# A six-layer decoder block in one kernel: the second batch one layer behind the first, and PSUM handed out bank by bank

## The chip, the cores and the metric

The kernel runs on one core of one Trainium2 chip. The metric is the device time of one execution in microseconds; the median of three runs of the kernel before is 465.75 (465.73 to 467.76). The core has five engines with a queue each, in the order in which the program issues: TensorE (PE in the profile; PEld is its weight load), VectorE (DVE), ScalarE (ACT), GpSimd (POOL) and SyncE (SP, which here only issues DMAs). An engine that waits for a semaphore holds up all that stands behind it in its own queue. Matmuls write to PSUM, which this kernel uses as eight banks of 512 float32 numbers a partition.

## The reference

Two batches of 512 tokens with 128 features go through six layers, each with a layer norm in front and a residual add behind:

```python
x = x + _L0_attn_ref(_layernorm(x), ...)                # one head of 128, softmax over 512 keys
x = x + _L0_xattn_ref(_layernorm(x), ctx_1024, mask, ...)   # 16 heads of 8 over 77 context keys
x = x + _L0_ffn_ref(_layernorm(x), Wg, W1, b1, W2, b2)  # 8 experts of 128-256-128, top 2 of a router
x = x + _L1_attn_ref(_layernorm(x), Wq, Wk, Wv, Wg)     # retention: 16 heads, decay mask, sum of |qk|
x = x + _L1_xattn_ref(_layernorm(x), ctx_1024, ctx_1024, _lenS2, ...)  # 16 heads, 77 past + 512 new keys
x = x + _L1_ffn_ref(_layernorm(x), W1, b1, ...)         # 512 hidden features, a sine in between
```

The kernel numbers the layers 0 to 5. All six are computed in float32, with scores of the small heads from pairs of float16 (a high and a low part).

## The kernel before

Everything stays in SBUF; weights come in seven chunks at the start (the last one later). The work is cut in **units** (layer, batch). For each unit there are three generators per engine: `begin` (norm, transposes, projections), `bulk` (the attention or the experts themselves) and `end` (the way back to the residual). The four engines PE, DVE, ACT (and POOL, SP, by hand) each run the same sequence of units. `weave` says what stands beside what: while the bulk of one unit is issued, its side stream is the `end` of the unit before and the `begin` of the unit after, so (0,0), (0,1), (1,0), (1,1), (2,0), ... follow each other, both batches finish a layer before either starts the bulk of the next, and the table `ORDER` says after how many steps of the main stream how many steps of the side stream are issued, on each engine apart. Nothing is scheduled at run time.

What the prediction follows, batch 0 first:

- *Start.* POOL clears `kbd` and `vst` (L1626 to 1628), then computes the reciprocal deviation of the norm (L1615, L1616). SP loads the first batch, weight chunk 0, then the second batch.
- *Layer 0.* Four score tiles of 128x512 (L711), maximum on DVE (L1225), exponential on ACT (L1537), transposes (L717), evacuated in turn by DVE (L1230) and ACT, one sum (L725), projection (L432), residual (L939).
- *Context keys.* Once for both batches, PE stacks the 77 keys of the four head groups (L443, L444), and DVE writes them block by block into the widened `kbd` (L957, four instructions of 32 partitions a batch). POOL's zeros stand between the blocks.
- *Layer 1.* Per slot j (four slots a batch, four groups of heads in each): a tile of scores for the maximum (L498) and the maximum itself (DVE L973) for four token blocks, a transpose of the maxima (L483), the shift of the queries (DVE L985), the scores as two tiles of two banks (L509), two exponentials of 77x1024 (ACT L1392), and the sum over values (L529). Maxima run two slots ahead. At the end come transposes (L863, L870), division (L1299, L1300), projection and residual (L939).
- *Layer 2.* Router logits (L432), fourteen small DVE operations (L1086 to L1108), a transpose of the scores (L623). Then per expert: one broadcast tile of its scores (L761), two hidden tiles (L766), ReLU on ACT (L1559), the product with the scores on DVE (L1255), and sixteen matmuls into the sum (L745).
- *Layer 3.* Per head group: near scores (L785) masked on DVE (L1270) with absolute value on ACT (L1573); far scores (L789 to L791), absolute value by ACT (L1578) and DVE (L1277) in turn; `far_sums` (L802) and `near_sums` (L815, L818) of slot j-1 add up denominators and near outputs in one bank, which ACT evacuates (`PT`, L1369).
- *Layers 4 and 5.* Cached attention like layer 1 with 589 keys (L500, L973, L509, L529), and the last feed-forward.

PSUM is split in two tiles of two banks (`pair0`, `pair1`) and four of one (`one0` to `one3`); `claim` takes the next buffer of a ring and makes PE wait until its last user drained it. Layer 1 uses (2, 3) for its maxima and (4, 5) for sums; the experts use five buffers, of which two are pairs used for one bank only.

Of the kernel before, what the change touches and what calls it, by code (L numbers as in the profile page):

```python
# [27 lines left out]
F16 = mybir.dt.float16  # L28
# [7 lines left out]
NC = S // 128  # L36
# [44 lines left out]
def offsets(pairs):  # L81
    at, out = 0, {}
    for name, n in pairs:
# [20 lines left out]
    ("dve", "open"): (0, 1, 0, 0, 2, 2),  # L104
    ("dve", 0, 0): (0, 1, 2, 0, 0, 2),
    ("dve", 0, 1): (3, 0, 0, 0, 0, 3, 0, 0, 1, 1),
    ("dve", 1, 0): (4, 0, 0, 0, 1, 0, 0, 1, 0, 0, 0, 2, 1),
    ("dve", 1, 1): (0, 0, 0, 3, 2, 1, 1, 0, 5),
    ("dve", 2, 0): (1, 1, 0, 0, 2, 1, 1, 1, 0, 1, 0, 3, 0, 1),
    ("dve", 2, 1): (0, 0, 1, 2, 1, 1, 1, 1, 0, 0, 2, 3, 0, 0, 1, 1),  # L110
    ("dve", 3, 0): (1, 1, 1, 0, 0, 2, 1, 1, 1, 0, 3, 0, 1, 3, 1),
    ("dve", 3, 1): (0, 0, 0, 0, 3, 2, 2, 1, 4, 0, 6, 1, 1, 2, 2, 3),
    ("dve", 4, 0): (0, 0, 1, 2, 0, 2, 1, 1, 1, 1, 1, 0, 0, 0, 3, 1, 0, 2, 2),
    ("dve", 4, 1): (
        0, 0, 0, 0, 0, 0, 0, 0, 0, 0, 0, 0, 0, 1, 1, 0, 3, 0, 1, 0, 1, 0, 1, 1, 0, 0, 0, 0, 0, 0, 0, 1, 0,
        0, 0, 0, 3, 0, 0, 0, 1),
# [1703 lines left out]
```

## Time and profile before

| | |
|---|---|
| median of three runs | 465.75 us |
| profiled execution | 468.72 us |
| its span | 466.6 us |
| PE busy | 392.0 us (84%) |
| DVE, ACT, POOL busy | 297.9, 237.4, 42.1 us |
| mean granted clock of TensorE | 0.945 |

All rows come from the profiled execution. It took 3.0 us longer than the median and 2.1 us longer than its span. Busy is the share of time in which an engine executes; PEclk is the clock granted to TensorE, 1.00 for 2.4 GHz and 0.50 for 1.2 GHz, averaged over the stretch. A row of the timeline gives start, duration, engine, line, tile written <- tiles read, and in brackets how long the engine idled before it and what released it. One transpose or matmul in float32 counts as one or two records (the `xN` at the end).

### The profile page before, as it was taken

Reading aid. Unit: us, or ns where it says so; the run is one execution under the profiler, and the core shown is the slowest. Engines: PE = TensorE matmul, PEld = TensorE weight load, DVE = VectorE, ACT = ScalarE, POOL = GpSimd, SP = SyncE. Lnnn points to the kernel's source line nnn. Section 1 sums busy time; section 2 is a strip of 40 time slices with the busy share of each in tenths; the row PEclk is TensorE's granted clock in tenths of the full one; section 3 lists DMA queues with packets and bytes.
Section 4 is the critical chain, followed back from the end, with each engine's and each line's share of the span. In section 5 each row is a group of like instructions: output and inputs, shape, how many; then the busy total and the mean of one; then the engine's idle time right before and its main releaser. Section 6 shows DMA issues by size and latency. Waiting matters only on the chain.

```text
span 466.6 us, 7318 instructions
## 1 busy us (share of the span) xinstructions
PE 392.0 (84%) x2796; PEld 206.8 (44%) x2796; DVE 297.9 (64%) x696; ACT 237.4 (51%) x344; POOL 42.1 (9%) x51
## 2 busy tenths in 40 slices
PE   2979578877999999889875887778999999999756
PEld 1566232434767666656553443412333233422326
DVE  4366634553694552557459559689779999825745
ACT  1414237442434335354763472554775665588745
POOL 7702200010000100000001200102000000010020
PEclk9999859976999999989999799989999999999959
DMA  7700000000000001200100010000000000000001
GB/s 257 302 2 0 0 1 1 1 0 1 1 1 0 1 1 40 86 1 1 36 14 1 1 35 10 4 1 0 13 13 11 4 9 1 0 1 1 2 0 45
DMA packets 6823, 10.53 MB, mean 23 GB/s; under 512 B 1515, under 2 KB 5765, under 8 KB 6405
## 3 DMA queue, kind: packets, MB, share of 16 engines
q1 hardware_dynamic: 6789, 10.07, 6.3%
q8 instruction: 22, 0.36, 0.3%
q14 instruction: 12, 0.10, 0.1%
HBM read 7.45 MB, written 0.52 MB: 17 GB/s over the span
## 4 chain that ended last, share of the span: by engine, by line
PE 38%; DVE 13%; ACT 6%; issue 4%; POOL 0%; DVEq 0%; ACTq 0%
PE one L529 8%; PE pair L509 6%; DVE Mn L973 5%; PE one L500 4%; PE one L802 3%; PE one L427 2%; DVE big L1270 2%; ACT PT L1369 2%; PE one L815 2%; PE one L432 2%; PE one L498 1%; PE one L443 1%; PE one L818 1%; PE one L745 1%; PE one L785 1%
## 5 line engine op out<-in xcount | busy, mean ns | idle before, releaser
L1392 ACT ACTIVATE big<-pair 128x1024 f32<-128x1024 f32 (+1 forms) x96 | 95.3, 1021 | 48.1 <-PE pair L509 47.4
L973 DVE TENSOR_REDUCE Mn<-one 128x1 f32<-128x512 f32 x128 | 80.7, 682 | 11.9 <-PE one L500 11.8
L529 PE MATMUL one<-big,vst 128*32 128x512 f32 (+1 forms) x384 | 53.5, 633 | 1.6 <-ACT PT L1369 1.6
L500 PE MATMUL one<-kw,qst 128*128 128x512 f16 x128 | 42.9, 384 | 7.9 <-DVE Mn L973 7.2
L509 PE MATMUL pair<-qst,kw 128*128 128x512 f16 x128 | 37.3, 381 | 1.0 <-DVE qst L985 0.6
L1573 ACT ACTIVATE big<-big 128x512 f32<-128x512 f32 x32 | 20.2, 630 | 35.3 <-DVE big L1270 32.3
L745 PEld LDWEIGHTS one<-params,big 128*128 128x128 f32 x256 | 30.6, 192 | 4.1 <-issue 3.8
L1270 DVE TENSOR_TENSOR big<-one,params 128x512 f32<-128x512 f32 x32 | 21.7, 684 | 16.6 <-PE one L785 16.3
L745 PE MATMUL one<-params,big 128*128 128x128 f32 x256 | 31.3, 275 | 0.0
L427 PE MATMUL one<-xnT,params 128*128 128x512 f32 x48 | 27.8, 699 | 1.6 <-ACT xnT L1369 1.6
L1615 POOL TENSOR_SCALAR veps<-mv 128x4 f32<-128x4 f32 x12 | 3.2, 264 | 271.2 <-DVE mv L923 271.2
L500 PEld LDWEIGHTS one<-kw,qst 128*128 128x128 f16 x128 | 12.3, 97 | 34.3 <-DVE Mn L973 21.4
L498 PE MATMUL one<-kbd,qst 128*128 128x308 f16 x64 | 19.8, 328 | 6.6 <-DVE Mx L973 5.3
L1255 DVE TENSOR_TENSOR big<-pair,big 128x512 f32<-128x512 f32 x20 | 13.5, 689 | 16.2 <-ACT big L1559 15.7
L498 PEld LDWEIGHTS one<-kbd,qst 128*128 128x128 f16 x64 | 6.5, 101 | 38.7 <-issue 12.3
L509 PE MATMUL pair<-qst,kbd 128*77 128x512 f16 x64 | 21.1, 417 | 0.6 <-DVE qst L985 0.6
L766 PE MATMUL one<-xnT,params 128*128 128x512 f32 x42 | 20.8, 597 | 0.5 <-DVE X L939 0.5
L973 DVE TENSOR_REDUCE Mx<-one 128x4 f16<-128x308 f32 x32 | 14.3, 481 | 10.7 <-PE one L498 10.1
L1559 ACT ACTIVATE big<-one,params 128x512 f32<-128x512 f32 x21 | 14.3, 687 | 11.8 <-PE one L766 11.7
L509 PEld LDWEIGHTS pair<-qst,kw 128*128 128x128 f16 x128 | 11.7, 98 | 16.5 <-ACT big L1392 4.2
L1369 ACT ACTIVATE PT<-one 128x512 f32<-128x512 f32 x26 | 15.2, 587 | 6.7 <-PE one L818 3.4
L930 DVE TENSOR_SCALAR xn<-X,mv,rstd 128x128 f32<-128x128 f32 x48 | 14.3, 360 | 5.6 <-POOL rstd L1616 5.5
(271 smaller groups left out, 716.1 us busy)
## 6 DMA issues: line engine op xcount, KB each, us to landing
kw<-kst SPq DMA_DIRECT2D x64, 32.0 KB, 1.9
params<-par_dram SPq DMA_DIRECT2D x1, 1408.0 KB, 13.4
params<-par_dram SPq DMA_DIRECT2D x1, 1116.0 KB, 9.0
params<-par_dram SPq DMA_DIRECT2D x1, 1024.0 KB, 10.8
params<-par_dram SPq DMA_DIRECT2D x1, 904.0 KB, 4.6
halves<-half_dram SPq DMA_DIRECT2D x1, 800.0 KB, 6.9
params<-par_dram SPq DMA_DIRECT2D x1, 526.0 KB, 14.0
X<-x_dram SPq DMA_DIRECT2D x2, 256.0 KB, 3.6
```

The source lines that it names most:

```text
L427: pe.matmul(t.ap[:, 0:n], w, xnT[:, b] if rhs is None else rhs, start=True, stop=True).then_inc(t.filled, 1)
L498: pe.matmul(t.ap[:, 0:G * KC], q, kbd[:, b, s], start=True, stop=True).then_inc(t.filled, 1)
L500: pe.matmul(t.ap, q, kw[:, j % KR, g], start=True, stop=True).then_inc(t.filled, 1)
L509: mm = pe.matmul(t.wide[0:nk, i], keys, qst[:, b, s], start=True, stop=True)
L529: mm = pe.matmul(t.ap[32 * g:32 * g + 32], window(vst[0:nk, b, k], 4 * g + s), big[0:nk, 2 * buf + g % 2], start=first, stop=last)
L745: mm = pe.matmul(y.ap[:, c * 128:(c + 1) * 128], big[:, 8 + buf, c * 128:(c + 1) * 128], par_of("c_w2")[:, (2 * e + hf) * 128:(2 * e + hf ...
L766: pe.matmul(t.ap, w, xnT[:, b], start=True, stop=True).then_inc(t.filled, 1)
L973: v.tensor_reduce(dst, src, AX.X, ALU.max).then_inc(t.drained, 1)
L1270: v.tensor_tensor(big[:, n % 8].rearrange("p (c q) -> p c q", c=NC), t.ap.rearrange("p (c q) -> p c q", c=NC), par_of("d_tri").unsqueeze(1 ...
L1369: a.activation(dst, t.ap[:, 0:n], ACT.Identity, bias=bias, scale=scale).then_inc(t.drained, 1)
L1392: a.activation(big[0:nk, 2 * buf:2 * buf + 2], t.wide[0:nk], ACT.Exp, scale=SCALE).then_inc(t.drained, 1)
L1573: a.activation(big[:, 8 + n % 8], big[:, n % 8], ACT.Abs).then_inc(absd_ready, 1)
```

## The change

- **Order of units.** `weave` now runs two chains against each other with one table entry per engine, `"rise"`: batch 0 through layers 0, 1 and the bulk of 2, batch 1 through layers 0, 1 and the begin of 2, so that batch 1 is about one layer behind. From the experts of batch 1 on, units follow as before with their own table entries. All entries of `ORDER` are new. Semaphores that counted both batches are now one per batch.
- **PSUM.** Buffers 6 to 9 are the single banks of the two pairs; `claim` waits for the holder of each bank. Each unit has its own ring.
- **Layer 1.** Scores are one bank per group of heads, so exponentials are 32 of 77x512 in place of 16 of 77x1024. DVE writes the context keys in one instruction a batch to `kctx`; SP copies them to `kbd` with four DMAs a batch, for layers 1 and 4.
- **Layer 2.** Hidden tiles of the first two experts come before the router's scores; afterwards they stay two experts ahead. Buffers in `big` are 4 and 4 in place of 8 and 8.
- **Layer 3.** `far_sums` of the slot before moves from behind the first group of a slot to behind the second, `near_sums` from groups 1, 2 to 2, 3; ACT's evacuation of that bank moves to the start of the slot after next.
- **Norms.** Transposes wait for each quarter of the normalised tile apart. POOL computes the first norms before its memsets; SP loads both batches before weight chunk 0.

```diff
 ORDER = {
+    ("pe", "rise"): (
+        2, 0, 0, 0, 1, 2, 0, 1, 0, 0, 0, 0, 0, 0, 0, 1, 0, 0, 0, 0, 0, 2, 0, 0, 1, 0, 0, 3, 0, 0, 0, 0, 2,
...
+        BANKS = [(0, 1), (2, 3), (4,), (5,), (6,), (7,), (2,), (3,), (0,), (1,)]
...
-            if uses[u]:
-                pe.wait_ge(t.drained, uses[u])
+            for held in {holder[k] for k in BANKS[u] if k in holder}:
+                pe.wait_ge(held.drained, held.nth)
+            for k in BANKS[u]:
+                holder[k] = t
...
-        ALL = (2, 3, 4, 5, 0, 1)
-        MOE_RING = [(0, 1, 2, 3, 5), (0, 1, 2, 3, 4)]
-        RINGS = {0: ALL, 1: (2, 3), 3: (2, 3, 4), 4: (2, 3, 4)}
+        RINGS = {(0, 0): (2, 3, 4, 8), (0, 1): (5, 6, 7, 9), (1, 0): (2, 3, 4), (1, 1): (5, 9),
+                 (2, 0): (2, 3, 8), (2, 1): (2, 3, 8, 9), (3, 0): (2, 3, 4), (3, 1): (2, 3, 4),
+                 (4, 0): (2, 3, 4), (4, 1): (2, 3, 4), (5, 0): (2, 3, 4), (5, 1): TAIL}
+        SCORES = {0: (8, 9), 1: (6, 7)}
+        SUMS = {0: 4, 1: 5}
...
+            first = itertools.chain(begin(0, 0), bulk(0, 0), end(0, 0), begin(1, 0), bulk(1, 0), end(1, 0), begin(2, 0),
+                                    bulk(2, 0))
+            second = itertools.chain(begin(0, 1), context(), bulk(0, 1), end(0, 1), begin(1, 1), bulk(1, 1), end(1, 1),
+                                     begin(2, 1))
+            merge(ORDER[eng, "rise"], first, second)
...
+                for g in range(G):
+                    score(j, g)
+                    if s + LEADING["b"] < SL:
+                        lead(j + LEADING["b"], g)
+                    if g == 1 and s + 1 < SL:
+                        shift(j + 1)
+                    if g == 2 and s:
+                        flush(j - 1)
...
             def norm_T(l, b):
-                pe.wait_ge(xn_ready, l * B + b + 1)
...
                 for c in range(NC):
+                    pe.wait_ge(xn_ready[b], NC * l + c + 1)
                     mm = pe.transpose(t.ap[:, c * 128:(c + 1) * 128], xn[:, b, c, :], ident)
...
             def experts(b):
+                for e in range(HIDDEN_FIRST):
+                    hidden(e, b)
...
+                    if e + HIDDEN_FIRST < NE:
+                        hidden(e + HIDDEN_FIRST, b)
...
                     ret_scores(j, g)
-                    if g == 0 and j:
+                    if g == 1 and j:
                         far_sums(j - 1)
-                    if g in (1, 2) and j:
-                        near_sums(j - 1, ((0, 1), (2, 3))[g - 1])
+                    if g in (2, 3) and j:
+                        near_sums(j - 1, ((0, 1), (2, 3))[g - 2])
...
             def context_rows(tag, b):
 
                 t = full(("kc", tag, b))
-                for g in range(G):
-                    r = slice(32 * g, 32 * g + 32)
-                    ins = v.tensor_tensor(kbd[r, b, :, g * KC:(g + 1) * KC],
...
+                v.tensor_tensor(kctx[:, b], t.ap[:, 0:SL * KC].rearrange("p (s k) -> p s k", s=SL),
+                                kadd[:, b].unsqueeze(1).to_broadcast([128, SL, KC]), ALU.add).then_inc(t.drained, 1)
...
-                        if n >= 8 and hf == 0:
+                        if n >= 4 and hf == 0:
 
-                            before = (n - 8) // 2
+                            before = (n - 4) // 2
                             ready(("sb", before % NE, before // NE))
...
+                    if g == 0 and j >= 2:
+                        evac(("nt", (j - 2) % SL, (j - 2) // SL), oT[:, (j - 2) // SL, (j - 2) % SL])
                     ready(("dg", j, g))
...
+            def spread_context(tag):
+
+                for b in range(B):
+                    t = tiles[("kc", tag, b)]
+                    sp.wait_ge(t.drained, t.nth)
+                    for g in range(G):
+                        r = slice(32 * g, 32 * g + 32)
+                        sp.dma_start(kbd[r, b, :, g * KC:(g + 1) * KC], kctx[r, b]).then_inc(kbd_in[b], 16)
```

Three places where instructions moved. First DVE, from the last copies of batch 0's layer 0 to its norm for layer 1; `kbd`, `kadd`, `lo` and `vst` belong to the context keys. Before:

```order
L957 TENSOR_TENSOR kbd<-one,kadd 32x4x77 x8
L1230 COPY PT<-one 128x512
L1233 RECIPROCAL rinv<-rowsum 128x4
L1237 TENSOR_TENSOR Osb<-pair,rinv 128x4x128
L939 TENSOR_TENSOR X<-pair,R 128x512
L920 BN_STATS bn<-X 128x6 x4
L923 BN_AGGR mv<-bn 128x2 x4
L1225 TENSOR_REDUCE negmax<-one 128x1 x4
L1230 COPY PT<-pair 128x512
L930 TENSOR_SCALAR xn<-X,mv,rstd 128x128 x4
```

And now:

```order
L1277 COPY PT<-one 128x512 x2
L1280 RECIPROCAL rinv<-rowsum 128x4
L1284 TENSOR_TENSOR Osb<-one,rinv 128x4x128
L994 TENSOR_TENSOR X<-one,R 128x512
L1064 TENSOR_SCALAR kadd<-mask_u,params 128x77
L1000 SCALAR_TENSOR_TENSOR lo<-one,params,hi 128x77
L1068 TENSOR_TENSOR vst<-pair,params 77x16x8
L1064 TENSOR_SCALAR kadd<-mask_u,params 128x77
L1000 SCALAR_TENSOR_TENSOR lo<-pair,params,hi 128x77
L1068 TENSOR_TENSOR vst<-pair,params 77x16x8
L976 BN_STATS bn<-X 128x6 x4
L979 BN_AGGR mv<-bn 128x2 x4
```

The blocks of `kbd` are gone from between the copies, the rest of the context work stands between the residual `X` and its statistics, and the maxima and the copy of batch 1 are no longer ahead of the normalised `xn`.

Second PE, at the first experts of batch 0 (`kst,halves` is the broadcast tile, `xnT,params` a hidden tile, `params,PT` a transpose at the end of layer 1 of batch 1, `qst,kbd` a score tile and `big,vst` a sum of layer 1 of batch 1). Before:

```order
L623 MATMUL one0<-params,small9 8x128 x4
L863 MATMUL one1<-params,PT 128x128 x4
L863 MATMUL one0<-params,PT 128x128 x4
L761 MATMUL pair0<-kst,halves 128x512
L766 MATMUL pair1<-xnT,params 128x512
L766 MATMUL one0<-xnT,params 128x512
L863 MATMUL one1<-params,PT 128x128 x4
L863 MATMUL one3<-params,PT 128x128 x4
L761 MATMUL pair0<-kst,halves 128x512
L766 MATMUL pair1<-xnT,params 128x512
L766 MATMUL one0<-xnT,params 128x512
L870 MATMUL one1<-params,Osb 128x128 x4
```

And now:

```order
L811 MATMUL one0<-params,small9 8x128 x4
L601 MATMUL pair1<-qst,kbd 77x512
L613 MATMUL pair0<-big,vst 32x512 x4
L819 MATMUL one1<-kst,halves 128x512
L800 MATMUL pair0<-xnT,params 128x512
L800 MATMUL one0<-xnT,params 128x512
L601 MATMUL pair1<-qst,kbd 77x512 x3
L819 MATMUL one1<-kst,halves 128x512
L800 MATMUL pair0<-xnT,params 128x512
L800 MATMUL one0<-xnT,params 128x512
L601 MATMUL pair1<-qst,kbd 77x512
L613 MATMUL one3<-big,vst 32x512 x4
```

Scores and sums of batch 1's layer 1 stand between the experts of batch 0, where its closing transposes stood. The broadcast tile always goes to `one1` and the hidden tiles to `pair0` and `one0`, three banks in turn.

Third PE in layer 3, around one `far_sums` (`Aoff`): the scores of a group are the rows with `qst,kw`. Before:

```order
L785 MATMUL one<-qst,kw 128x128 x4
L789 MATMUL pair<-qst,kw 128x384
L790 MATMUL pair<-qst,kw 128x128
L791 MATMUL pair<-qst,kw 128x256
L802 MATMUL one<-Aoff,params 32x384 x3
L802 MATMUL one<-params 32x384
L802 MATMUL one<-Aoff,params 32x128 x3
L802 MATMUL one<-params 32x128
L802 MATMUL one<-Aoff,params 32x256 x3
L802 MATMUL one<-params 32x256
```

And now:

```order
L839 MATMUL one<-qst,kw 128x128 x4
L843 MATMUL pair<-qst,kw 128x384
L844 MATMUL pair<-qst,kw 128x128
L845 MATMUL pair<-qst,kw 128x256
L692 MATMUL one<-vtok,Osb 128x128 x3
L839 MATMUL one<-qst,kw 128x128 x4
L843 MATMUL pair<-qst,kw 128x384
L844 MATMUL pair<-qst,kw 128x128
L845 MATMUL pair<-qst,kw 128x256
L856 MATMUL one<-Aoff,params 32x384 x3
L856 MATMUL one<-params 32x384
L856 MATMUL one<-Aoff,params 32x128 x3
```

The sums stand behind two groups of scores of the next slot, not one.

## Rows read from the trace of the kernel before

**Rows 1.** the page, part 2 (40 slices of 11.7 us)
```profile
PE   2979578877999999889875887778999999999756
...
PEclk9999859976999999989999799989999999999959
```

**Rows 2.** stretches: us, PE, PEld, DVE, ACT, POOL, PEclk, DMA, GB/s
```profile
8.53:110.90 102.37, 79.75 (x424) 42.76 (x425) 52.37 (x145) 41.61 (x69) 17.15 (x14) 0.88 0.11 43
49.40:65.00 15.60, 8.04 (x30) 3.15 (x27) 9.09 (x27) 3.01 (x4) 2.53 (x3) 0.67 0.00 1
98.30:110.90 12.60, 10.31 (x44) 5.16 (x45) 3.83 (x20) 5.26 (x9) 0.00 (x0) 0.53 0.00 1
110.90:194.80 83.90, 80.58 (x471) 57.46 (x469) 46.43 (x121) 31.59 (x53) 3.32 (x6) 0.99 0.03 7
```

**Rows 3.** timeline at the start: us, us, engine, operation [idle <-releaser]
```profile
4.64 0.38 POOL L1628 MEMSET vst<- 128x160 f32 x1
...
7.39 1.08 DVE L930 TENSOR_SCALAR xn<-X,mv,rstd 128x128 f32<-128x128 f32 x4
...
8.53 1.11 PE L422 MATMUL one<-params,xn 128*128 128x128 f32 x4 [8.53 <-DVE xn L930]
```

**Rows 4.** timeline of DVE, batch 0 from layer 0 to 1
```profile
25.74 3.91 DVE L957 TENSOR_TENSOR kbd<-one,kadd 32x308 f16<-32x308 f32 x8
...
29.68 0.69 DVE L1230 COPY PT<-one 128x512 f32<-128x512 f32 x1
...
34.82 0.69 DVE L939 TENSOR_TENSOR X<-pair,R 128x512 f32<-128x512 f32 x1 [1.25 <-PE pair L432]
...
36.75 2.45 DVE L1225 TENSOR_REDUCE negmax<-one 128x1 f32<-128x512 f32 x4
...
39.72 1.10 DVE L930 TENSOR_SCALAR xn<-X,mv,rstd 128x128 f32<-128x128 f32 x4
```

**Rows 5.** timeline of PE, batch 1 in layer 0, then layer 1
```profile
43.19 3.73 PE L725 MATMUL pair<-vtok,PT 128*128 128x128 f32 x32
...
49.37 0.42 PE L498 MATMUL one<-kbd,qst 128*128 128x308 f16 x2
...
54.63 0.82 PE L498 MATMUL one<-kbd,qst 128*128 128x308 f16 x2 [4.83 <-DVE Mx L973]
```

**Rows 6.** groups by form, 49 to 111 us: busy us, mean ns
```profile
L1392 ACT ACTIVATE big<-pair 77x1024 f32<-77x1024 f32 x16 | 16.3, 1018 | 17.0 <-PE pair L509 16.7
...
L973 DVE TENSOR_REDUCE Mx<-one 128x4 f16<-128x308 f32 x32 | 14.3, 481 | 10.7 <-PE one L498 10.1
...
L1369 ACT ACTIVATE PT<-one 128x512 f32<-128x512 f32 x8 | 4.6, 581 | 0.0
...
L985 DVE TENSOR_TENSOR qst<-one,qst 128x512 f16<-128x512 f16 x8 | 3.4, 421 | 1.9 <-PE one L483 1.7
```

**Rows 7.** timeline of DVE, layer 1 of batch 0 ends
```profile
93.68 0.69 DVE L939 TENSOR_TENSOR X<-one,R 128x512 f32<-128x512 f32 x1 [1.60 <-PE one L432]
```

**Rows 8.** timeline of the experts, PE and DVE
```profile
110.91 0.63 PE L761 MATMUL pair<-kst,halves 128*128 128x512 f16 x1
...
142.78 0.38 PE L761 MATMUL pair<-kst,halves 128*128 128x512 f16 x1
...
146.50 0.38 PE L761 MATMUL pair<-kst,halves 128*128 128x512 f16 x1
...
148.43 1.95 PE L745 MATMUL one<-params,big 128*128 128x128 f32 x16
...
148.55 1.50 DVE L1255 TENSOR_TENSOR big<-pair,big 128x512 f32<-128x512 f32 x2 [2.22 <-ACT big L1559]
```

**Rows 9.** waits of PE, 195 to 300: total us, times, longest
```profile
PE pair L789 <- ACT Aoff L1578: 7.3, 4, 3.4
PE one L802 <- ACT PT L1369: 4.1, 6, 1.4
```

**Rows 10.** the page, part 6: DMA issues, KB each, us to landing
```profile
kw<-kst SPq DMA_DIRECT2D x64, 32.0 KB, 1.9
```

More of the change, by code:

```diff
@@ L299, in decoder @@
         kw_in = [sem(f"kw_in{n}") for n in range(KR)]
+        kbd_in = [sem(f"kbd_in{b}") for b in range(B)]
         ones_ready = sem("ones_ready")
@@ L399, in weave, with cached_heads @@
                 pass
-        def head_bulk(tag, l, b, start, half):
-            if b == 0:
-                yield from start()
-            keys = key_tiles(tag)
+        def cached_heads(b, half):
+            keys = key_tiles("e")
             for s in range(SL):
@@ L550, in half @@
                     if n == 0:
-                        ready(("mT", tag, j))
-                    score_tile(tag, j, *keys[k], gp)
-                    maxima = ahead(tag, j, n)
-                    late = maxima[-1:] if gp == 1 and tag == "e" else []
+                        ready(("mT", "e", j))
+                    score_tile("e", j, *keys[k], gp)
+                    maxima = ahead(j, n)
+                    late = maxima[-1:] if gp == 1 else []
                     for m in maxima[:len(maxima) - len(late)]:
-                        max_tile(tag, *m)
@@ new lines, in context_score, with context_values @@
+            def context_score(j, g):
+                b, s = j // SL, j % SL
+                if g == 0:
+                    ready(("mT", "b", j))
+                t = claim(pe, ("sc", "b", j, g), SCORES[b])
+                pe.matmul(t.ap[0:KC], kbd[:, b, s, g * KC:(g + 1) * KC], qst[:, b, s], start=True,
+                          stop=True).then_inc(t.filled, 1)
+            def context_values(j):
+                b, s = j // SL, j % SL
+                if s == 0:
+                    ready(("v", 1, b))
+                t = claim(pe, ("ov", "b", j), ring[b])
+                for g in range(G):
+                    ready(("sc", "b", j, g))
+                for g in range(G):
+                    mm = pe.matmul(t.ap[32 * g:32 * g + 32], window(vst[0:KC, b, NC], 4 * g + s),
+                                   big[0:KC, slot_of(j, g)], start=True, stop=True)
+                mm.then_inc(t.filled, 1)
@@ L572, in context @@
             def context():
-                for _ in range(3):
-                    yield
                 pe.wait_ge(par_in[1], 16)
@@ L753, in down, with hidden @@
                     mm.then_inc(y.filled, 1)
-            def experts(b):
+            def hidden(e, b):
+                for hf in range(2):
+                    t = claim(pe, ("h", e, b, hf), ring[b])
+                    w = par_of("c_w1")[:, e * FE + hf * 128:e * FE + (hf + 1) * 128]
+                    pe.matmul(t.ap, w, xnT[:, b], start=True, stop=True).then_inc(t.filled, 1)
+            def experts(b):
+                for e in range(HIDDEN_FIRST):
+                    hidden(e, b)
+                    yield
+                    if e == 0 and b >= 1:
+                        down(NE - 1, b - 1)
+                pe.wait_ge(score_ready, b + 1)
+                t = claim(pe, ("sT", b), ring[b])
+                for c in range(NC):
+                    mm = pe.transpose(t.ap[0:NE, c * 128:(c + 1) * 128], small[9][:, b, c], ident)
+                mm.then_inc(t.filled, 1)
+                yield
                 ready(("sT", b))
@@ L1068, in begin @@
                 yield
-                if (l, b) == CONTEXT_AT:
-                    for i in range(B):
-                        context_rows("e", i)
                 yield
@@ L1281, in bulk @@
             def bulk(l, b):
-                yield from (self_attention(b) if l == 0 else heads("b", l, b) if l == 1 else experts(b) if l == 2
-                            else retention(b) if l == 3 else heads("e", l, b))
+                yield from (self_attention(b) if l == 0 else
+                            context_heads(b, lambda j, c: maximum("b", j, c, -1), context_shift,
+                                          lambda j, g: None, lambda j: None) if l == 1 else
+                            experts(b) if l == 2 else retention(b) if l == 3 else heads(b))
             dens, fac, ss, rr, tmp, fin = f16h
```

521 lines of the change are left out of this document (259 added, 262 removed), and 28 rows, old and new, of the table ORDER.

## Prediction

> **What bounds the kernel now.** I read the page first. PE is busy for 84% of the span (the table above), so it sets the scale, but its first ten slices are ragged where later ones stand at 9, and the clock dips in the fifth, sixth, ninth and tenth [rows 1]. Then I cut the span into stretches at the stage borders that PE's timeline shows [rows 2]. From the first matmul at 8.53 us [rows 3] to the first broadcast tile of the experts at 110.91 [rows 8] PE is busy 79.75 of 102.37 us: 22.6 us idle. The mean clock there is 0.88, so about 24% of the stretch ran at 1.2 GHz; at a busy share of 0.78 that is 19 us of work worth 9.6. Layers 0 and 1 thus hold some 32 us that waiting and the low level took. The experts, 110.9 to 194.8, are PE's own: 80.58 of 83.90 us. Layers 4 and 5 are not rearranged in kind.
>
> Third, the timelines say who is waited for in layers 0 and 1. DVE writes `kbd` for 3.91 us between two copies of batch 0's layer 0, so the second copy comes at 29.68, the residual at 34.82, and the normalised input of layer 1 at 39.72 [rows 4]. PE then does batch 1's layer 0 sum (43.19), issues two maximum tiles at 49.37 and stands idle for 4.83 us, since DVE is busy closing batch 1's layer 0 [rows 5]. From there both batches are in the same latency-bound loop of layer 1; batch 0 leaves it at 93.68 [rows 6, 7].
>
> **The change, part by part.** I follow batch 0 through the new order with the old durations, at the full clock first, because its chain sets when the dense expert stage can start.
>
> *Start.* POOL's memsets, the last at 4.64 [rows 3], no longer stand ahead of the reciprocal deviation, and the second batch is loaded ahead of weight chunk 0. DVE did both batches' statistics before the first `xn` at 7.39 and waited for the second load; with it earlier `xn` starts near 6.4, and the transposes follow quarter by quarter. Gain 1.5 us (bounds 0, if chunk 0 becomes the late one, and 2).
>
> *Context keys.* The 3.91 us leave the path [rows 4]. Four DMAs a batch replace them; the nearest copy, of 32 KB, lands in 1.9 us [rows 10], so with issue the keys are there some 3.5 us after `kctx`, while PE does the projection and the query stacks: hidden, or up to 2 us late. The Trainium skill, "DMA: Bandwidth & Descriptors", section "Specifications", wants 512 bytes for a transfer at line rate, and the pieces here are 154 bytes; its section "Why small descriptors are slow (HBM only)" exempts copies inside SBUF. No run here shows such pieces yet; if they took twice as long, the first maximum would be 2 us later, still inside the range.
>
> *Layer 0 of batch 0.* Residual near 34.82 - 3.91 - 1.5 = 29.4, or a bit before. Then the six small context operations (about 1.5 us) stand ahead of the statistics, but batch 1's four maxima and its copy no longer stand ahead of `xn`: `xn` at 34 in place of 39.72. Batch 1's scores now wait behind batch 0's query stacks, to about 40. The first maximum tile of layer 1 goes out near 41, not 49.4, and DVE takes it at 43.6 instead of after 54.
>
> *Layer 1 of batch 0.* DVE has in its queue 16 maxima of 481 ns [rows 6], 7.7 us, four shifts of 421 ns, 1.7, and batch 1's four maxima (2.45) and two copies (0.69 each) [rows 4], 3.8, with its scaling, some 1.5: 14.7 us. That scaling waits for batch 1's sum, 3.73 us on PE [rows 5], with DVE's maxima of batch 0 queued behind it: 4 us. So the last shift comes near 43.6 + 14.7 + 4 = 62. Behind it stand the last slot's four exponentials and two sums, an evacuation, two rounds of transposes, eight short divisions, a second evacuation, the projection and the residual, at 0.5 to 1 us a step: 11 us, an estimate. The residual is there at 73, not 93.68 [rows 7]. Exponentials: 16 of 1.018 us [rows 6] become 32 of half the width; at 0.51 each ACT would have nothing more, at the 581 ns of an evacuation of that width 2.3 us, at 0.7 6 us, spread over two batches and beside DVE's work. I take nothing for it; uncovered, it costs the 3 that lie between.
>
> *Router of batch 0.* It took 110.91 - 93.68 = 17.2 us [rows 7, 8], at the low level of the clock. Without waiting 14 would do, but now ten of batch 1's maxima and three shifts stand among its DVE rows (10 x 0.48 + 3 x 0.42 = 6 us), and a wait or two, so 21: first broadcast tile at 94. That is 17 us earlier.
>
> *The low clock level.* In my walk PE is thin while batch 0 closes layer 0 (28 to 38) and again around 66 to 82, where one batch ends layer 1 and the other begins it. Before, the stretches from 49.4 to 65 and from 98.3 to 110.9 had 0.67 and 0.53, each after PE had waited [rows 2, 5]. I charge two such stretches again: some 10 us of PE's work on the chain at twice its time, of which half is covered: 5 us. First broadcast tile at 99, a gain of 12. The Trainium skill, "TensorE: Matmul & The Clock Gate", section "What's actually happening", says that the throttled state is the default and activity releases it; the trace agrees (0.53 and 0.67 after waits, 0.99 in the dense stage). By it the thin stretches stay slow; without it the sum would be 5 us better.
>
> *Experts.* One expert takes 146.50 - 142.78 = 3.72 us [rows 8], PE-bound. What stands behind the first broadcast tile changes a little: broadcast and hidden tiles of one expert take 148.43 - 146.50 = 1.93 us, so the hidden tiles of two experts that now go first are some 3.4 us less; seven scores, three sums and half of the transposes of batch 1's layer 1 are now behind it. I take +2 us, an estimate between 0 and 4. At the old pace layer 3 starts 10 us earlier than 194.8. Three banks in turn make each broadcast tile wait for DVE's pair of products of the expert before: 1.50 us [rows 8], which now starts at once because the hidden tiles are two experts ahead. That leaves over 1 us of the 3.72; price 0 if DVE comes on time.
>
> *Retention.* PE waited 4.1 us in six places for ACT's evacuation of the sums before `far_sums` could claim the bank [rows 9]; issued a slot later, that evacuation is long done. In exchange the third group's far scores need the pair that ACT can free only after `far_sums`: its absolute value of 128x768, 0.87 us by width from the 581 ns [rows 6], with a part hidden, so 0.7 us in each of eight slots, 5.6 us. The kind already costs 7.3 us [rows 9], in four places. Bounds: +5.6 - 4.1 = 1.5 us slower, to about 7 us faster, where those 7.3 also shrink and side work fills the rest. I take -3.5, nearest to the row for the wait that goes away. Layers 4 and 5 keep their work and rings: 0, with 2 either way for the new table.
>
> *Sum.* -12 + 2 - 3.5 = -13.5 us (the start is inside the 12). Against the profiled execution's 468.7 that is 455.2. The median of the runs is 3.0 below it; the same difference from 465.75 gives 452.3, and I say 452.
>
> **The rivals.** *Dense rise* (448 or less): the two batches fill each other so well that PE never drops to 1.2 GHz for long. For it: 32 us to be had, and different layers side by side wait for different engines. Against: DVE's queue still serialises batch 1's closing of layer 0 with batch 0's maxima. Without the 5 us charged, and with the full 7 in retention: 465.75 - 15 - 7 = 444; the bound, with two thirds of the 32 recovered (21) and the 7, is 438.
>
> *Little moves* (460 to 463.4): keys late by 2, ACT's 3 uncovered, retention at its bad bound of +1.5: -12 + 2 + 2 + 3 + 1.5 = -3.5, 462. With another 2 us lost to the router's rows it is no change at all.
>
> *Slower: three banks choke the experts.* PE holds the next hidden tile until ACT's ReLU freed its bank, ReLU waits until DVE's products two experts back are done, and PE's queue has all of the next expert behind it. Before, a broadcast tile was held for 148.55 + 1.50 - 146.50 = 3.55 us [rows 8]. If DVE, busy with batch 1's layer 1 and norms, keeps it as long, the ReLU pair, about as long as the products, ends near 5, and each of 16 experts loses about 1 us; with DVE 0.6 later still, 1.6 us: 26 us, less the 13.5, gives 478. It decides from 0.85 us an expert. Against it: with hidden tiles ahead, DVE no longer waits for ACT in the steady state.
>
> **How the numbers follow.** Chances: forecast (448 to 460) 0.50, dense rise 0.18, little moves 0.10, no change 0.08, slower 0.14. A measurement can tell 0.5% from no change, 2.3 us, that is 463.4 to 468.1. Faster is 0.50 + 0.18 + 0.10 = 0.78, same 0.08, slower 0.14. The range of 438 to 467 leaves out under a tenth on the fast side and about 0.12 on the slow side; the forecast's own range is 448 to 460.
>
> **What would show it.** First broadcast tile of the experts near 99 us (94 to 104) and layer 3's first scores near 185; `xn` of layer 1 near 34; expert pace of 3.7 us; `far_sums` without waits for ACT's evacuation, and new ones of some 0.7 us for ACT's `Aoff`. I am wrong if the experts start on time but run at 4.5 us each, or if the clock shows more low stretches ahead of them than the two of before.

## The result, and the profile after

The changed kernel took 452.19 us (median of 4 runs, 445.98 to 455.72; the kernel before beside them 466.75), 0.9605 of the time before, 95% interval 0.9479 to 0.9732. Medians here count every run, while ratios leave out the slow ones, those over 1.5% above the kernel's fastest (here 452.89 and 455.72). A second measurement (e5 below) gave 450.70 and 0.9655 (0.9613 to 0.9697). The prediction said 452 and faster. The total fits; two of its terms do not, and their errors cancel.

The profiled execution took 451.48 us, with a span of 449.6 (468.72 and 466.6 before). PE's busy tenths and its clock, from the page of the kernel after (40 slices of 11.2 us), answer to [rows 1]:

```profile
PE   2958878698999899979987888779999999999666
PEclk9995996869999999999998999999999999999969
```

PE is as ragged in the first ten slices as before, and the clock dips there in the fourth slice and from the seventh to the ninth. Cut at the same borders as [rows 2], with two more behind: first transposes, first broadcast tile, layer 3's first scores, first and last cached score, end (columns as in [rows 2]: length, busy time of PE, PEld, DVE, ACT, POOL, then PEclk, DMA share, GB/s). After:

```profile
8.10:106.80 98.70, 79.02 (x403) 45.56 (x403) 46.76 (x137) 42.27 (x81) 20.64 (x16) 0.86 0.13 51
106.80:189.90 83.10, 80.52 (x489) 56.96 (x490) 42.77 (x117) 31.87 (x58) 3.31 (x6) 1.00 0.04 8
189.90:281.10 91.20, 78.41 (x1067) 48.05 (x1066) 66.07 (x132) 51.30 (x86) 5.90 (x9) 0.98 0.08 25
281.10:417.10 136.00, 128.06 (x720) 43.50 (x720) 108.66 (x233) 92.57 (x104) 6.19 (x8) 1.00 0.02 5
417.10:449.60 32.50, 20.64 (x122) 13.78 (x120) 19.04 (x47) 18.31 (x32) 3.11 (x3) 0.89 0.06 17
```

And of the kernel before the stretches that [rows 2] do not have:

```profile
194.80:295.20 100.40, 81.52 (x1067) 48.80 (x1065) 66.94 (x132) 52.10 (x86) 5.90 (x9) 0.95 0.07 21
432.80:466.60 33.80, 21.89 (x124) 14.23 (x122) 19.59 (x48) 19.07 (x32) 3.12 (x3) 0.85 0.06 16
```

Of 17.0 us of span, the start gave 0.4, the rise (layers 0 and 1 and the router) 3.7, the experts 0.8, the stretch from layer 3's first scores to the first cached score (retention, below) 9.2, the cached attention 1.6 (137.6 to 136.0) and the tail 1.3. So over half came from the stage for which I had forecast 3.5, and the wavefront with the start, for which I had forecast 12, shows 4.1. Not all of the 9.2 is the new arrangement: the granted clock of that stretch was 0.95 before and 0.98 after, and e11 below puts a price on that. The rise after, in the timeline of the kernel after:

```profile
8.11 1.97 PE L452 MATMUL one<-params,xn 128*128 128x128 f32 x8 [8.11 <-DMA params<-par_dram]
28.61 0.69 DVE L994 TENSOR_TENSOR X<-one,R 128x512 f32<-128x512 f32 x1 [1.25 <-PE one L462]
33.79 1.16 PE L452 MATMUL one<-params,xn 128*128 128x128 f32 x4 [5.22 <-DVE xn L986]
79.74 0.69 DVE L994 TENSOR_TENSOR X<-one,R 128x512 f32<-128x512 f32 x1 [2.27 <-PE one L462]
106.82 0.39 PE L819 MATMUL one<-kst,halves 128*128 128x512 f16 x1 [0.73 <-DVE kst L1294]
189.92 0.39 PE L839 MATMUL one<-qst,kw 128*128 128x128 f16 x4
```

Batch 0 closes layer 0 at 28.61 and layer 1 at 79.74 (34.82 and 93.68 before [rows 4, 7]), 14 us earlier, and the first broadcast tile comes only 4 us earlier (106.82 against 110.91 [rows 8]).

### The profile page after: what moved, and what is told of

The parts are those of the page before. It is cut to its first block, busy times and chain, and to the rows that moved or that the text cites. A ratio compares the mean times of both kernels' runs of the same rounds, so it can differ in the third digit from the quotient of the medians.

```text
span 449.6 us, 7342 instructions
## 1 busy us (share of the span) xinstructions
PE 386.7 (86%) x2796; PEld 207.8 (46%) x2796; DVE 287.1 (64%) x684; ACT 237.6 (53%) x360; POOL 42.0 (9%) x51
## 4 chain that ended last, share of the span: by engine, by line
PE 66%; DVE 17%; ACT 9%; issue 4%; DMA 1%; POOL 1%; SPq 0%; DVEq 0%; ACTq 0%; POOLq 0%
PE one L558 7%; PE one L786 6%; PE pair L539 6%; DVE Mn L1026 5%; PE one L457 4%; PE one L530 4%; PE pair L800 3%; PE one L800 3%; PE one L462 2%; PE one L856 2%; PE one L473 2%; PE one L528 2%; PE one L452 2%; PE pair L462 2%; PE pair L601 2%
## 5 line engine op out<-in xcount | busy, mean ns | idle before, releaser
L1436 ACT ACTIVATE big<-pair 128x1024 f32<-128x1024 f32 (+1 forms) x80 | 79.4, 1023 | 35.6 <-PE pair L539 35.0
L1026 DVE TENSOR_REDUCE Mn<-one 128x1 f32<-128x512 f32 x128 | 80.6, 681 | 11.5 <-PE one L530 11.3
L558 PE MATMUL one<-big,vst 128*32 128x512 f32 (+1 forms) x320 | 42.6, 605 | 1.4 <-ACT PT L1419 1.3
L1459 ACT ACTIVATE big<-pair 77x512 f32<-77x512 f32 x32 | 18.1, 590 | 14.7 <-PE pair L601 14.5
L452 PE MATMUL one<-params,xn 128*128 128x128 f32 x48 | 10.3, 348 | 18.1 <-DVE xn L986 10.0
L1303 DVE TENSOR_TENSOR big<-one,big 128x512 f32<-128x512 f32 x24 | 15.4, 684 | 16.1 <-PE one L819 16.1
L457 PE MATMUL one<-xnT,params 128*128 128x512 f32 x38 | 22.5, 718 | 1.9 <-ACT xnT L1419 1.8
L1618 ACT ACTIVATE big<-pair,params 128x512 f32<-128x512 f32 x17 | 11.4, 683 | 22.1 <-DVE big L1303 22.1
L1419 ACT ACTIVATE xnT<-one 128x512 f32<-128x512 f32 x12 | 7.1, 595 | 28.8 <-PE one L452 28.8
L528 PE MATMUL one<-kbd,qst 128*128 128x308 f16 x55 | 16.7, 313 | 4.1 <-DVE Mx L1026 2.9
L539 PEld LDWEIGHTS pair<-qst,kw 128*128 128x128 f16 x128 | 11.5, 98 | 16.7 <-ACT big L1436 5.2
L473 PE MATMUL one<-hi,halves 128*128 128x512 f16 (+1 forms) x37 | 14.2, 396 | 4.4 <-DVE lo L1000 3.7
```

The lines of the kernel that those rows point to most:

```text
L457: pe.matmul(t.ap[:, 0:n], w, xnT[:, b] if rhs is None else rhs, start=True, stop=True).then_inc(t.filled, 1)
L473: pe.matmul(o, half_of(names[0])[:, s * 128:(s + 1) * 128], hi[:, b, which, src], start=True, stop=False)
L528: pe.matmul(t.ap[:, 0:G * KC], q, kbd[:, b, s], start=True, stop=True).then_inc(t.filled, 1)
L539: mm = pe.matmul(t.wide[0:nk, i], keys, qst[:, b, s], start=True, stop=True)
L558: mm = pe.matmul(t.ap[32 * g:32 * g + 32], window(vst[0:nk, b, k], 4 * g + s), big[0:nk, 2 * buf + g % 2], start=first, stop=last)
L1026: v.tensor_reduce(dst, src, AX.X, ALU.max).then_inc(t.drained, 1)
```

## The experiments

Each line is one profiled execution cut at the same borders, then the median of all runs and the ratio to the kernel before with its interval. Rise starts at the first transposes. The kernel before was run again beside each set: 467.20 (e1 to e4), 466.91 (e5 to e8), 466.71 (e9 to e12). A profiled execution is not the median one: e7's is its fastest (444.22), while e9's (449.02) and e4's (460.23) are 2.7 and 3.9 us above their medians.

```
kernel                       rise  experts retention attention tail | median us  ratio (95%)
before                      102.4   83.9    100.4     137.6    33.8 | 466.75
after                        98.7   83.1     91.2     136.0    32.5 | 452.19  0.9605 (0.9479-0.9732)
e5 after again               98.4   83.1     91.2     136.0    32.5 | 450.70  0.9655 (0.9613-0.9697)
e1 before, sums moved       102.6   84.9    101.9     136.4    33.9 | 470.40  1.0077 (1.0051-1.0104)
e6 before, late rows        103.1   84.2    100.7     138.0    32.9 | 468.24  1.0030 (1.0007-1.0053)
e2 before, both             102.7   84.9     92.3     137.0    33.0 | 460.47  0.9854 (0.9829-0.9879)
e3 after, sums back          93.5   83.1     98.8     136.0    32.3 | 453.26  0.9721 (0.9673-0.9769)
e4 after, sums, rows back    99.4   83.1     99.2     135.3    33.4 | 456.32  0.9735 (0.9696-0.9775)
e8 after, chunk 0 earlier   100.7   83.1     91.2     136.0    32.7 | 452.37  0.9689 (0.9629-0.9749)
e7 after, filler             91.8   83.1     91.3     136.0    32.6 | 448.26  0.9582 (0.9540-0.9623)
e10 filler, keys by DVE      99.2   83.1     91.4     136.5    32.9 | 452.81  0.9664 (0.9619-0.9709)
e9 filler, other bank        95.3   83.1     92.7     136.0    32.4 | 446.30  0.9579 (0.9547-0.9611)
e12 as e9, more filler       91.1   83.0     91.4     136.0    32.6 | 444.06  0.9525 (0.9501-0.9548)
e11 before, filler          102.1   84.7     97.9     137.6    33.8 | 467.03  1.0005 (0.9981-1.0030)
```

**Where the gain behind the experts comes from: e1 to e4 and e6.** The change does two things there: it issues the sums later, and it has new rows in the order table for layers 3, 4 and the closing ("late rows").

e1, the kernel before with

```diff
-                    if g == 0 and j:
+                    if g == 1 and j:
                         far_sums(j - 1)
-                    if g in (1, 2) and j:
-                        near_sums(j - 1, ((0, 1), (2, 3))[g - 1])
+                    if g in (2, 3) and j:
+                        near_sums(j - 1, ((0, 1), (2, 3))[g - 2])
```

and ACT's evacuation as in the change. 

> The kernel before with one edit: far_sums is issued a slot later (g == 1), near_sums at g 2 and 3, ACT's evacuation of the sums two slots later; before's tables stay. Theory S (the sums' new place is most of the 9.2 us that the stretch from layer 3's first scores to the first cached scores became shorter, 100.4 to 91.2): 457 to 460. Theory T (the new tables for layers 3 and 4 and the closing did it): 464 to 466. Theory W (the stretch was shorter only because a clock that had not dropped gave it back, and the wavefront ahead of it is the whole of the lasting gain): 464 to 467.

Measured 470.40: no theory said slower. e2 adds the late rows:

```diff
-    ("pe", 3, 0): (1, 0, 0, 3, 1, 1, 0, 1, 1, 0, 1, 2, 2, 1, 0, 2),
...
+    ('pe', 3, 0): (0, 0, 1, 0, 0, 0, 4, 1, 0, 2, 1, 2, 2, 2, 1),
...
```

and so on for the three engines. 

> The kernel before with the sums' new place and also after's rows of the order table for layers 3, 4 and the closing; layers 0 to 2 are as before. S and T alike: 455 to 458, the 17 us less the 4.9 that were there ahead of layer 3. W: 464 to 467.

Measured 460.47, with the stretch at 92.3: nearer to S and T than to W, 2.5 us above their range and 3.5 below W's. e3 and e4 go the other way, from the changed kernel, with the inverse of e1's diff, and of e1's and e2's. 

> The changed kernel with the sums put back (far_sums at g == 0, near_sums at g 1 and 2, ACT's evacuation at the fourth slot); its tables stay. S: 458 to 461. T: 452 to 454. W: 452 to 453.

 

> The changed kernel with the sums put back and before's rows of the order table for layers 3, 4 and the closing: the first three layers alone are changed. S and T: 460 to 463, a gain of 3 to 5 us. W: 452 to 455.

e3 measured 453.26, as T said and nearly as W did, but its stages say something else: the stretch is back at 98.8, and the profiled rise took 93.5, at a granted clock of the run (0.977) that four of the six runs had. By the total I would have concluded that the sums' place is worth nothing. e4's 456.32 lies between the theories, its stretch at 99.2 (at a granted clock of 0.95, where e3's had 0.98). e6 is the kernel before with the late rows alone. 

> The kernel before with after's rows of the order table for layers 3, 4 and the closing, the sums where they were. Theory P (new place and new rows gain only as a pair: the stretch from layer 3's first scores to the first cached scores took 100.4 us before, 101.9 with the place alone, 98.8 with the rows alone in the changed kernel, 92.3 with both): that stretch 98 to 101, time 464 to 468. Theory T (the rows do it by themselves where layers 0 to 2 are the old ones): 92 to 94, time 458 to 461.

Measured 468.24 and 100.7: theory P. Each edit alone costs (0.8% and 0.3%, with intervals clear of 1), and both together take 8 us from that stretch, with the old rise (100.4 to 92.3) as with the new (99.2 in e4 to 91.2). A part of the 8 is the clock, which theory W had suspected. e11, tried below for the rise, has layer 3 as the kernel before, and its stretch came out at another clock than the 0.95 shown above. The rows are e11, then e2:

```profile
195.40:293.30 97.90, 78.83 (x1066) 47.43 (x1063) 66.92 (x131) 52.06 (x86) 5.90 (x9) 0.98 0.07 22
196.60:288.90 92.30, 78.60 (x1067) 48.06 (x1066) 67.33 (x132) 51.23 (x86) 5.90 (x9) 0.98 0.08 23
```

About the same number of records keeps PE busy for 78.83 us in e11 and 81.52 in the kernel before, and the stretch is 2.5 us shorter. At the same clock of 0.98 the pair is thus worth 5.6 us (e11 to e2) to 6.7 (e11 to the kernel after); the other 2.5 of the 9.2 are an estimate of what the low level took from the profiled execution before. PE's waits say where the pair's gain comes from (total us, times, longest). In e1, the place alone:

```profile
PE pair L789 <- ACT Aoff L1580: 9.1, 7, 2.8
PE one L422 <- DVE xn L930: 2.9, 2, 1.7
PE one L427 <- ACT xnT L1369: 1.4, 1, 1.4
PE one L802 <- ACT PT L1369: 0.7, 1, 0.7
```

In e6, the rows alone (the same statements stand six lines higher in its file):

```profile
PE one L796 <- ACT PT L1363: 6.9, 5, 3.3
PE pair L783 <- ACT Aoff L1572: 4.6, 5, 1.6
```

In e2, both:

```profile
PE pair L783 <- ACT Aoff L1574: 5.8, 5, 2.8
PE one L421 <- ACT xnT L1363: 1.1, 1, 1.1
```

And in the kernel after:

```profile
PE pair L843 <- ACT Aoff L1639: 4.9, 5, 1.7
PE one L457 <- ACT xnT L1419: 1.1, 1, 1.1
```

The place does what I said: `far_sums`' wait for ACT's evacuation falls from 4.1 [rows 9] to 0.7. But under the old rows the next layer's transposes and other side work are due where PE now has no sums to do, and wait for DVE's `xn` (2.9) and ACT's `xnT` (1.4), and the wait for `Aoff` grows from 7.3 [rows 9] to 9.1. The rows move that side work. Without the new place they trade one wait for the other: that for `Aoff` falls to 4.6, that for the evacuation grows to 6.9, 11.5 together against 11.4 before. With both edits no long wait for the evacuation is left, and `Aoff` stands at 5.8 and 4.9. That the order of the side work decides this is read from the waits; no run moved one statement of it alone.

**What the rise is worth, and the clock: e5, e7, e11, e12.** e5 is the changed kernel once more. 

> The changed kernel itself, in more runs, for the spread. Theory L (its time is set by whether PE's thin stretches ahead of the experts fall to 1.2 GHz: one program gave a rise of 98.7 us at a mean clock of 0.86 and, with the same instructions up to the experts, 93.5 at 0.95): runs spread over 446 to 456 us, the time falling with the granted clock of the run by about 2.9 us for each 0.01 (445.98 at 0.973, 455.72 at 0.942), median 449 to 453. Theory N (the spread is noise that has nothing to do with the clock): no such order.

Six runs: 447.88 us at a granted clock of 0.969, 450.20 to 451.61 at 0.958 (four of them), 453.66 at 0.947: L, 2.6 us for each 0.01. Where the clock is lost is seen in three windows (28 to 44, 68 to 80, 84 to 100 us) of the kernel after:

```profile
28.00:44.00 16.00, 9.21 (x39) 4.57 (x38) 5.93 (x22) 4.03 (x6) 2.53 (x3) 0.68 0.06 11
68.00:80.00 12.00, 10.15 (x53) 6.12 (x51) 4.57 (x21) 3.84 (x7) 2.53 (x3) 0.72 0.00 0
84.00:100.00 16.00, 13.42 (x52) 7.10 (x51) 10.39 (x37) 5.39 (x11) 0.71 (x1) 0.68 0.00 1
```

and of e3, whose instructions are the same up to the experts:

```profile
28.00:44.00 16.00, 9.21 (x45) 4.70 (x44) 6.95 (x24) 4.48 (x8) 2.53 (x3) 0.79 0.06 11
68.00:80.00 12.00, 7.96 (x49) 4.40 (x48) 5.63 (x22) 4.71 (x8) 2.69 (x4) 1.00 0.00 0
84.00:100.00 16.00, 14.12 (x76) 6.61 (x74) 8.97 (x33) 9.59 (x18) 0.00 (x0) 0.89 0.00 1
```

PE is thin in the first two (9.21 us busy of 16; 7.96 of 12 at the full level); one execution kept 2.4 GHz in the second and the other did not, and with the two other windows that is 5 us of rise (98.7 against 93.5). e7 fills PE's long waits:

```diff
...
+            def keep_busy(t, n):
+                pe.wait_ge(half_in, 16)
+                for _ in range(n):
+                    pe.matmul(t.ap, ident16, halves[:, 0:512], start=True, stop=True)
...
                 t = claim(pe, ("xT", l, b), ring[b])
+                if (l, b) == (1, 0):
+                    keep_busy(t, 18)
                 for c in range(NC):
...
+                    if tag == "b" and s == 0:
+                        keep_busy(t, 6)
+                        ready(("qT", 1, b))
```

> The changed kernel with PE kept busy in three of its long waits: 18 matmuls of 128x512 (about 4 us) into the bank that batch 0's layer 1 transposes then overwrite, in the 5.2 us ahead of them, and 6 (1.3 us) ahead of the first query stack of layer 1 in each batch, where PE waits 1.57 us. They compute nothing that is used. Theory L (the low level follows PE's waits and costs 6 to 10 us): no 1.2 GHz stretch at 32 to 44 us, a rise of 91 to 95 us in place of 98.7, median 444 to 449, and the runs closer together. Theory N (filling in does nothing, the low level comes anyway): 450 to 455 as without.

```profile
28.00:44.00 16.00, 14.26 (x68) 6.12 (x65) 8.67 (x28) 5.28 (x10) 2.53 (x3) 1.00 0.06 10
68.00:80.00 12.00, 9.45 (x54) 5.10 (x50) 5.78 (x23) 4.91 (x8) 2.53 (x3) 1.00 0.00 0
84.00:100.00 16.00, 13.71 (x68) 6.24 (x68) 8.46 (x31) 10.07 (x19) 0.00 (x0) 0.89 0.00 1
```

Measured 448.26 (444.22 to 448.60, clock 0.969 to 0.984): L, though the intervals of e7 and e5 still touch; e12 below, with more filler, is clear of e5. The first two windows stand at 1.00, and the rise takes 91.8. The Trainium skill, "TensorE: Matmul & The Clock Gate", section "What's actually happening", has activity release the low level; the trace agrees, with 0.68 and 0.72 in the first two windows without the filler and 1.00 with work there that computes nothing. The timeline of e7 gives the walk nearly without the low level:

```profile
27.86 4.05 PE L449 MATMUL one<-halves 128*128 128x512 f16 x18
33.15 1.10 PE L459 MATMUL one<-params,xn 128*128 128x128 f32 x4 [1.24 <-DVE xn L997]
36.82 0.75 DVE L1011 SCALAR_TENSOR_TENSOR lo<-one,params,hi 128x512 f16<-128x512 f32 x1 [1.17 <-ACT hi L1435]
64.39 0.62 PE L612 MATMUL pair<-qst,kbd 128*77 128x512 f16 x2 [0.78 <-DVE X L1005]
73.97 0.69 DVE L1005 TENSOR_TENSOR X<-one,R 128x512 f32<-128x512 f32 x1 [2.27 <-PE one L469]
99.33 0.39 PE L830 MATMUL one<-kst,halves 128*128 128x512 f16 x1 [0.73 <-DVE kst L1305]
```

e11 gives the kernel before a filler: 18 matmuls after the second maximum tile of layer 1, in another bank, and 10 ahead of the router's transposes.

```diff
...
+                if (l, b) == (2, 0):
+                    keep_busy(t, 10)
...
+                            if (j, m) == (0, (1, -1)):
+                                keep_busy(claim(pe, ("fill", 0), (4,)), 18, done=True)
```

> The kernel before, with PE kept busy in two of its waits by matmuls of 128x512 that nothing uses: 18 in the 4.83 us after the second maximum tile of layer 1, 10 in the 2.61 us ahead of the router's transposes. Theory L (its stretches at 1.2 GHz, from 55 to 69 and from 99 to 112, come from these waits): both gone, the first broadcast tile at 104 to 107 in place of 111, time 460 to 463. Theory N: 465 to 467.

Measured 467.03: no difference, but not a clean N, since half of the edit was misplaced:

```profile
92.13 0.69 DVE L950 TENSOR_TENSOR X<-one,R 128x512 f32<-128x512 f32 x1 [1.60 <-PE one L441]
96.79 4.02 PE L419 MATMUL one<-halves 128*128 128x512 f16 x10 [2.61 <-DVE xn L941]
```

In the kernel before PE waits for `xn` first and claims the bank then, so the second filler ran behind the wait and put 4.02 us on the path. The first one worked in the profiled execution: from batch 0's residual of layer 0 (35.56) to that of layer 1 took 56.6 us, 58.9 before. Even the second gave most of its price back: from layer 1's residual to the first broadcast tile (110.70) took 18.6 us, 17.2 before, so with 4.02 us of filler in it the way became only 1.3 longer, at a granted clock of 0.82 in place of 0.66. Some 2.7 us is therefore what the low level took ahead of the router before, an estimate from these two executions. The total shows neither gain.

**Terms of the rise: e8, e9, e10.** e8 loads weight chunk 0 between the two loads of x:

```diff
                 sp.dma_start(X[:, b], x[b].rearrange("(c p) d -> p c d", p=128)).then_inc(x_in[b], 16)
-            load_chunk(0)
+                if b == 0:
+                    load_chunk(0)
```

> The changed kernel with weight chunk 0 issued between the two loads of x. The first transposes waited for chunk 0 until 8.11 us in the changed kernel (8.53 before, for xn). If the order of issue decides when it lands, the first transposes start at 6.4 to 7.4 us; if the bytes of all three decide, near 8 as now. No difference that the time can show in so few runs (0.7 us against a spread of 10).

```profile
5.83 0.87 DVE L976 BATCH_NORM_STATS2 bn<-X 128x6 f32<-128x128 f32 x4 [1.16 <-DMA X<-x_dram]
7.03 1.08 DVE L986 TENSOR_SCALAR xn<-X,mv,rstd 128x128 f32<-128x128 f32 x4
7.49 1.16 PE L452 MATMUL one<-params,xn 128*128 128x128 f32 x4 [7.49 <-DVE xn L986]
```

The transposes start at 7.49 and no longer wait for the weights; now DVE waits 1.16 us for the second x and does batch 1's statistics ahead of batch 0's `xn`. The next thing that PE waits for shows after 0.6 us, which is no more than the start varies without the edit (7.4 to 8.1 us in e3, e5, e7, e9 and the kernel after).

e10 is e7 with the context keys of layer 1 written by DVE into their four blocks again. 

> The kernel with the filler, and the context keys of layer 1 written by DVE in four blocks again instead of one write and four DMAs a batch. Theory K (DVE's time is on the path there): two batches of 3.91 us in place of 0.48 stand ahead of the low part of batch 0's queries, which moves from 36.8 to about 42.4; the rise 97 in place of 91.8, time 453 to 455. Rival H (it would have been hidden: DVE idles 2.94 us at 37.6 and 1.17 at 35.7): the rise 93 to 94, time 449 to 451.

```profile
35.16 1.94 DVE L1027 TENSOR_TENSOR kbd<-one,kadd 32x308 f16<-32x308 f32 x4 [0.78 <-PE one L481]
37.14 1.94 DVE L1027 TENSOR_TENSOR kbd<-pair,kadd 32x308 f16<-32x308 f32 x4
39.12 0.75 DVE L1014 SCALAR_TENSOR_TENSOR lo<-one,params,hi 128x512 f16<-128x512 f32 x1
```

I had read the 3.91 of [rows 4] as one batch's; its eight instructions are both batches'. So `lo` moved by 1.8 us (39.12 against 36.82, with batch 0's residual already 0.5 later), not 5.6. The median of 452.81 is 4.5 over e7's, more than that: it is near K's range, but not by K's sum. In the profiled execution PE then idles again at 36 to 40 us, and its clock is 0.57 from 40 to 44. At the same granted clock (446.77 at 0.985 against 444.22 at 0.984) the difference is 2.5.

e9 moves one sum to another bank:

```diff
...
+                    if b:
+                        ring[1] = (6,)
                     token_major(("y", 0, b), b, ...
```

> The kernel with the filler, and the closing sum of batch 1's layer 0 put into bank 2, which is free then, in place of bank 1, which batch 0's scores use in turn. Theory B (batch 0's end of layer 1 is late because its scores wait for that shared bank until DVE has written batch 1's residual, 0.78 us on PE and 1.53 us on ACT in the filler's trace, at 64.4 and 64.8): the wait goes, batch 0's layer 1 residual comes near 72.2 in place of 73.97, the rise is 90 in place of 91.8, time 446 to 447.5. Rival D (DVE, which closes batch 1's layer 0 and normalises it from 63.64 to 68.23 ahead of batch 0's divisions, sets it): residual 73.5 to 74, no difference.

Median 446.30, in B's range, but the ratios of e9 and e7 (0.9579 and 0.9582) do not tell the two apart. At 0.976 to 0.977 it took 445.09 and 445.31, e7 446.24 at 0.977, so about 1 us by single runs. Its own profiled execution hides it, since the clock was 0.59 from 68 to 72 us and the residual came at 74.62. e12, which has e9's edits and more filler, shows it.

```diff
...
+                if tag == "b" and b == 1 and s < 2 and c % 2 == 0:
+                    f = claim(pe, ("fill", j, c), (4,))
+                    keep_busy(f, 3, done=True)
                 t = claim(pe, ("mx", tag, j, c, g), ring[b] if tag == "b" else MAXR)
```

> As e9, and three more matmuls that nothing uses ahead of every second maximum tile of batch 1's layer 1 in its first two slots, into bank 6, which is free then, against the low stretch that is left at 87 to 92 us. Theory L: no low stretch ahead of the experts, 2 us less than e9 and the least spread, 444 to 446. Rival: the 0.66 us each takes stands in the way of the batches' own tiles, 447 to 449.

```profile
63.42 0.41 PE L617 MATMUL pair<-qst,kbd 128*77 128x512 f16 x1 [0.33 <-ACT big L1477]
72.80 0.69 DVE L1012 TENSOR_TENSOR X<-one,R 128x512 f32<-128x512 f32 x1 [2.27 <-PE one L471]
```

The score no longer waits for DVE's `X`, and the residual comes 1.2 us earlier than e7's 73.97. Four runs, 443.79 to 445.45, at 0.980 to 0.985: the narrowest spread of all kernels with four runs or more, the median that L said, and 7 to 8 us faster than the changed kernel (450.70, 452.19). The window from 84 to 100 us still stands at 0.89, so L's end of all low stretches did not come.

## Why the prediction was right, and which steps were not

- **Start, 1.5 us forecast, 0.4 measured.** The bad bound's reason held: `xn` starts at 6.5, but chunk 0 became the late one (8.11, and 7.4 to 8.0 in other executions, a gain of 0.4 to 1.1). With it earlier (e8) the next wait, batch 1's statistics, leaves 1.0.
- **Context keys hidden: right.** 0.48 us a batch on DVE and eight DMAs of 19.2 KB that nothing on PE waited for; with DVE's four blocks put back (e10) the kernel takes about 2.5 longer at the same clock.
- **Layer 0 and layer 1 at full clock: right within 1 us.** Residual of layer 0 at 28.61 (forecast 29.4). That of layer 1 at 73.97 in e7, forecast 73; in the kernel after it is 79.74, and the difference is the low level but for 0.6 of start. The 73 is in part two sizes that cancel: in e7 the last shift starts at 59.73 (forecast 62), and the closing behind it takes 14.2 us (forecast 11). About 1 of those is the shared bank of e9 and e12. The exponentials, for which I took nothing, measured 590 ns each, 1.8 us more in all; no run shows whether that is covered.
- **Router: mis-sized.** Forecast 21 us behind that residual; e7 shows 99.33 - 73.97 = 25.4, the kernel after 27.1, the kernel before 17.2 [rows 7, 8]. Those 17.2 us were not all at the low level, as I read them: 0.53 from 98.3 on, 0.66 in all. In the kernel after all 16 maxima of batch 1 and its four shifts stand between that residual and the broadcast on DVE, where I had counted ten and three, and its queries' low part as well; each waits for its own tile from PE.
- **Low level: mis-sized.** I charged 5 us; first broadcast tile at 106.82 against 99.33 in e7 is 7.5, of which 6.9 lie behind the start (98.7 against 91.8) and some may be the fastest of e7's runs. There were three stretches, not two, which I had named as a sign of being wrong, and the tile lies outside my 94 to 104. So 5.3 us from the walk and 2.5 from the clock and the start make the 7.8 by which the forecast of 99 was missed.
- **Experts: +2 forecast, -0.8 measured.** The stage went from 83.9 to 83.1 us, so the slower rival, three banks that choke the experts, did not happen.
- **Retention: the step that failed.** The prediction took -3.5 for the sums' new place and "0, with 2 either way for the new table". Alone the place is 0.8% slower (e1) and the table 0.3% (e6); as a pair they take 8 us from that stretch. From before to after it lost 9.2, past the far bound of 7; without the 2.5 that e11 puts down to the clock it is 6.7, just inside. The 5.6 us of new waits for `Aoff` did not come: with the pair that wait falls from 7.3 to 4.9 and grows, to 9.1, only with the place alone. I had priced the wait that goes and the one that comes, but not where the side work falls, which the table sets. The cached attention and the tail gave 2.9 more, forecast 0; the clock may have a share in the first (0.99 before, 1.00 after). The tail goes with the rows, 32.3 to 33.0 us with the late rows and 33.4 to 33.9 without, at granted clocks of 0.82 to 0.89 either way; why is not explained here.
- **Sum.** In the profiled executions the rise was forecast 7.9 us too good (12 against 4.1) and all behind it 11.4 too bad (1.5 against 12.9: experts 2.8, retention 5.7 with the clock's 2.5 in it, the rest 2.9). What is left, 3.5, is the 13.5 forecast against 17.0 of span; the medians differ by 14.6 and, in e5, 16.2. That the number came within 1 us is luck, two wrong terms that cancel. That it is faster is not: the rise with neither half of the pair (e4, 0.9735) and the pair with the old rise (e2, 0.9854) are each faster, with intervals clear of 1.

## What to carry to other kernels

Price the new place of an operation and the table that sets its neighbours as one edit, or try the four combinations: here each half alone was slower. Compare kernels stage by stage, with each stage's granted clock, ahead of their totals: e3's total hid a loss of 7.6 us in one stage behind a rise that happened to keep its clock, and some 2.5 of the 9.2 us that layer 3 seemed to gain were the clock of one execution. Where PE waits on a latency-bound path, work that nothing uses, issued between the claim of a bank and the wait for its input, can be worth more than shortening the wait (e7 against e8 and e9); behind the wait it stands on the path, and what the clock gives back must pay for it first (e11).

## What was not expected of the hardware

- The same instructions in the same place kept 2.4 GHz in one execution and fell to 1.2 in another (68 to 80 us: 1.00 and 0.72). The changed kernel's time therefore spreads: in e5 over 6 us in six runs (447.88 at a granted clock of 0.969, 453.66 at 0.947). That of the kernel before spread over 5 in seventeen runs beside it (464.36 at 0.956, 469.54 at 0.945).
- Eight copies inside SBUF in pieces of 154 bytes, 19.2 KB each, landed in 1.9 us (median), the same as the 32 KB of [rows 10]; issue took SP 0.66 us each (5.26 for the eight).
